# The decay stage and the main stage of a state-space block put into one stage, with shared buffers and PSUM banks

**Profile.** How to read it: one execution, slowest core, us unless ns; L and a number is a source line. 1 busy time by engine, 2 the same in 40 slices (tenths; PEclk the granted TensorE clock), 3 DMA queues, 4 the chain that set the end, 5 groups by cost and what they waited for, 6 DMA issues and landing times.

```text
span 1997.8 us, 34425 instructions
## 1 busy us (share of the span) xinstructions
PE 1883.5 (94%) x13044; PEld 1511.7 (76%) x13044; DVE 1375.3 (69%) x2197; ACT 693.0 (35%) x1119; POOL 537.8 (27%) x372
## 2 busy tenths in 40 slices
PE   0687999999999999999999999999889999999998
PEld 0556778788777878778777878778767888888886
DVE  8957888788788888888788887888643333333335
ACT  1755333333333333333333333333442111211114
POOL 6760333333333333333333333333100000000000
PEclk9998999999999999999999999999889999999999
DMA  1622211111111111211211211210000001000102
GB/s 42 142 53 71 55 50 51 53 50 49 50 55 49 50 50 41 63 50 38 61 55 38 61 50 41 60 50 34 11 22 22 22 22 32 22 22 22 32 1 85
DMA packets 52017, 91.10 MB, mean 46 GB/s; under 512 B 15760, under 2 KB 16656, under 8 KB 51728
## 3 DMA queue, kind: packets, MB, share of 16 engines
q1 hardware_dynamic: 51856, 88.90, 15.0%
HBM read 74.72 MB, written 5.77 MB: 40 GB/s over the span
## 4 chain that ended last, share of the span: by engine, by line
PE 88%; DVE 2%; issue 1%; ACT 0%; POOL 0%; DMA 0%; ACTq 0%; DVEq 0%; POOLq 0%
PE pg L420 26%; PE po L1375 19%; PE ph L420 17%; PE trY L420 9%; PE po L1427 9%; PE trY L1360 4%; PE trY L1341 3%; PE ph L1303 1%; DVE nm_st L1079 0%; DVE acc L1077 0%; PE y L1314 0%; POOL M L1266 0%; ACT acc L923 0%; DVE hlo L1083 0%; PE trY L1322 0%
## 5 line engine op out<-in xcount | busy, mean ns | idle before, releaser
L1266 POOL TENSOR_TENSOR M<-Z,G 128x512 f32<-128x512 f32 x128 | 164.5, 1285 | 824.5 <-DVE Z L1130 824.5
L420 PE MATMUL pg<-hhi,whi 128*128 128x512 f32 x768 | 314.4, 409 | 3.9 <-DVE hlo L1083 3.9
L420 PE MATMUL pg<-hhi,wlo 128*128 128x512 f32 x768 | 302.8, 394 | 0.0
L420 PE MATMUL pg<-hlo,whi 128*128 128x512 f32 x768 | 301.6, 393 | 0.0
L1149 DVE SCALAR_TENSOR_TENSOR cv<-ph,par_j,cv 128x506 f32<-128x506 f32 (+2 forms) x384 | 285.5, 743 | 12.3 <-ACT cv L967 3.2
L1091 DVE TENSOR_TENSOR dec<-sg,trY 128x512 f32<-128x512 f32 x64 | 44.0, 688 | 278.8 <-PE trY L420 278.8
L420 PE MATMUL ph<-hhi,whi 128*128 128x512 f32 x512 | 200.8, 392 | 3.0 <-DMA one<-in_eye 3.0
L420 PE MATMUL ph<-hhi,wlo 128*128 128x512 f32 x512 | 201.1, 393 | 0.0
L420 PE MATMUL ph<-hlo,whi 128*128 128x512 f32 x512 | 200.6, 392 | 0.0
L967 ACT ACTIVATE cv<-ph,par_j 128x512 f32<-128x512 f32 x128 | 99.7, 779 | 252.3 <-PE ph L420 252.3
L983 ACT ACTIVATE hs<-cv 128x512 f32<-128x512 f32 x128 | 80.8, 631 | 281.0 <-DVE cv L1149 281.0
(11 more groups left out here) (222 smaller groups left out, 3500.4 us busy)
## 6 DMA issues: line engine op xcount, KB each, us to landing
dec<-decay SPq DMA_DIRECT2D x256, 128.0 KB, 2.9
stage<-in_w_mix SPq DMA_DIRECT2D x32, 516.0 KB, 4.3
Vs<-V SPq DMA_DIRECT2D x64, 128.0 KB, 2.3
wost<-in_w_out SPq DMA_DIRECT2D x16, 512.0 KB, 4.0
stage<-in_w_ffn SPq DMA_DIRECT2D x16, 512.0 KB, 3.5
wost<-in_w_down SPq DMA_DIRECT2D x8, 512.0 KB, 3.7
out<-acc SPq DMA_DIRECT2D x3, 1024.0 KB, 4.2
x<-in_x SPq DMA_DIRECT2D x1, 1024.0 KB, 5.0
```

The costliest lines, as they stand in the source:

```text
L420: mm = nc.tensor.matmul(out, w_of(w, k), h_of(h, k), start=(k == 0 and n == 0), stop=(k == KE - 1 and n == 2))
L1266: tt(M[:], Z[:], g.G[:, CP * tb:CP * tb + CP, :].unsqueeze(1).to_broadcast([P, 2, CP, CHUNK]), ALU.mult).then_inc(s["M"], 1)
```

**Starting point.**

- time, median of 3 (lowest, highest): 2001.51 us (2000.97, 2003.49)
- profiled execution: time, span: 1999.61 us, 1997.8 us
- TensorE busy, VectorE busy: 1883.5 us (94%), 1375.3 us (69%)
- chain that ended last: TensorE 88%, VectorE 2%

**Reference program.**

```python
proj = h @ W_in.T                       # gate 4096 | hidden 4096 | B 128, C 128 | dt 64
h_BC = silu(causal_conv4(hidden | B | C))
dt = softplus(dt + dt_bias);  At = -exp(A_log) * dt          # 64 heads
A_cum = cumsum(At) inside chunks of 64 tokens                 # the "decays"
M  = (C . B per chunk, "G") * exp(segsum(At))
Y  = M @ (hidden * dt) + decay of the chunk's state + D * hidden
yn = norm_w * rmsnorm(Y * silu(gate));  h = layernorm(h + yn @ W_out.T)
h  = layernorm(h + (silu(h @ Wg.T) * (h @ Wu.T)) @ Wd.T)
```

**Change tried.**

`phase_decays` is gone; its instructions stand at the head of each engine's stream in `phase_main`. Its working values (`vals`) lie in `acc`, which is not zeroed any more: the first pair's sums are copied into it. The cells use four PSUM banks of the main stage (`pb`) instead of two of their own; the convolution reads the bank itself, so the copy `raw` falls away and a bank is held until its convolution is done. Order on each engine: the first unit's two projections come behind the eighth cell and the turned decays, the chunk products G behind those, the copies of G behind the first unit's convolution. On VectorE the cells' convolutions 2 and 3 move behind the decay chain. The first weights of the output projection are loaded early. Core of the diff (new lines that only move are left out):

```diff
-def phase_decays(nc, d, g):
...
+        in_acc = g.acc[:].rearrange("p t e -> p (t e)").rearrange("p (i t h) -> p i t h", t=TT, h=HEADS)
+        vals = {n: in_acc[:, i] for i, n in enumerate(("xb", "ex", "un", "ln", "dt", "a", "z0"))}
+        pb = [po[0][:], po[1][:], y[:], trY[:, 1, :]]
+        pe_t = [ph[0][:], pg[:]]
...
             sp.dma_start(one[:, 0, :], d["eye64"]).then_inc(s["eye"], 16)
+            load_wo(0)
...
+            sp.wait_ge(dcs["out"], 80)
+            load_dec(0)
             load_dtz(0)
-            load_dec(0)
-            load_wo(0)
...
+            def take(n):
+                act.wait_ge(bcs["ph"], n + 1)
+                nc.scalar.activation(cells(n), cells_in(n), ACT.Identity,
+                                     bias=bpar[:, n % 2, 4:5], scale=bpar[:, n % 2, 3:4]).then_inc(bcs["cv0"], 1)
...
+            take(7)
+            for n in range(2 * NT):
+                act.wait_ge(bcs["conv"], 3 * n + 3)
+                nc.scalar.activation(cells(n), cells(n), ACT.Silu).then_inc(bcs["bc"], 1)
...
-                tt(g.acc[:, n, :], g.acc[:, n, :], po[m % 2][:], ALU.add).then_inc(s["acc"], 1)
+                if at < CP * NT:
+                    nc.vector.tensor_copy(g.acc[:, n, :], po[m % 2][:]).then_inc(s["acc"], 1)
+                else:
+                    tt(g.acc[:, n, :], g.acc[:, n, :], po[m % 2][:], ALU.add).then_inc(s["acc"], 1)
...
+            conv(0)
...
+            conv(1)
...
+            stt(vals["a"], vals["dt"], 0.0, A[:].unsqueeze(1).to_broadcast([P, TT, HEADS]), ALU.max, ALU.mult).then_inc(dcs["d"], 1)
+            conv(2)
+            conv(3)
+            for h2 in range(2):
+                ts(packed[:, :, 0, :, h2, :], by_head(vals["dt"])[:, :, :, :, h2], 0.0, None, ALU.max).then_inc(dcs["d"], 1)
...
+            conv(4)
+            dve.wait_ge(dcs["eT"], NT)
+            nc.vector.memset(eT[:, :, :, :, 0], 0.0).then_inc(dcs["zero"], 1)
+            for n in range(5, 2 * NT):
+                conv(n)
             for k in range(UNITS + 3):
...
+                if k == 0:
+                    for n in range(NT):
+                        dve.wait_ge(bcs["G"], n + 1)
+                        for q in range(2):
+                            rows = slice(64 * q, 64 * q + 64)
+                            nc.vector.tensor_copy(g.G[rows, CP * n:CP * n + CP, :],
+                                                  pb[n].rearrange("p (c m) -> p c m", c=CP)[rows, :, 64 * q:64 * q + 64]).then_inc(bcs["Gc"], 1)
...
+            def project_cells(n):
+                i, tb = n % 2, n // 2
+                if n < 4:
+                    pe.wait_ge(dcs["xT"], (n + 2) % 4 + 1)
+                else:
+                    pe.wait_ge(bcs["cv0"], n - 3)
+                    pe.wait_ge(bcs["conv"], 3 * (n - 4) + 3)
...
+            for n in range(1, 6):
+                project_cells(n)
+            pe.wait_ge(dcs["d"], A_READY)
...
+            project_cells(6)
+            pe.wait_ge(dcs["x"], 7)
+            turn_decays(0)
+            turn_decays(1)
+            project_cells(7)
+            turn_decays(2)
+            turn_decays(3)
             for k in range(UNITS + 3):
...
                     project(k, 1, pg[:]).then_inc(s["Ag"], 1)
+                    if k == 0:
+                        for n in range(NT):
+                            cell_products(n)
```

More of the change, by code:

```diff
@@ L422, in split_matmuls @@
     return mm
-def phase_decays(nc, d, g):
[L427 to L583, removed]
-            ts(t["un"][:], t["ex"][:], 1.0, None, ALU.add).then_inc(s_d, 1)
-            dve.wait_ge(s_d, 2)
-            stt(t["dt"][:], t["un"][:], -1.0, t["ex"][:], ALU.add, ALU.subtract).then_inc(s_d, 1)
-            conv(2)
-            conv(3)
-            dve.wait_ge(s_x, 6)
-            dve.wait_ge(s_d, 3)
-            tt(t["dt"][:], t["dt"][:], t["z0"][:], ALU.mult).then_inc(s_d, 1)
-            dve.wait_ge(s_d, 4)
-            tt(t["ln"][:], t["ln"][:], t["dt"][:], ALU.subtract).then_inc(s_d, 1)
-            dve.wait_ge(s_d, 5)
-            stt(t["dt"][:], t["xb"][:], 0.0, t["ln"][:], ALU.max, ALU.add).then_inc(s_d, 1)
-            dve.wait_ge(s_d, 6)
-            dve.wait_ge(s_neg, 1)
-            stt(t["a"][:], t["dt"][:], 0.0, A[:].unsqueeze(1).to_broadcast([P, TT, HEADS]), ALU.max, ALU.mult).then_inc(s_d, 1)
-            conv(4)
-            for h2 in range(2):
-                ts(packed[:, :, 0, :, h2, :], t["dt"][:].rearrange("p (t c) (j h) -> p j t c h", t=NT, h=2)[:, :, :, :, h2],
-                   0.0, None, ALU.max).then_inc(s_d, 1)
-            dve.wait_ge(s_x, 9)
-            dve.wait_ge(s_msk, 16)
-            for h2 in range(2):
-                ts(packed[:, :, 1, :, h2, :], t["z0"][:].rearrange("p (t c) (j h) -> p j t c h", t=NT, h=2)[:, :, :, :, h2],
-                   msk[:, P:P + 1], None, ALU.add).then_inc(s_d, 1)
-            conv(5)
-            dve.wait_ge(s_eT, NT)
-            nc.vector.memset(eT[:, :, :, :, 0], 0.0).then_inc(s_zero, 1)
-            conv(6)
-            conv(7)
-            for n in range(NT):
-                dve.wait_ge(s_G, n + 1)
-                for q in range(2):
-                    rows = slice(64 * q, 64 * q + 64)
-                    nc.vector.tensor_copy(g.G[rows, CP * n:CP * n + CP, :],
-                                          ph[n % 2][:].rearrange("p (c m) -> p c m", c=CP)[rows, :, 64 * q:64 * q + 64]).then_inc(s_Gc, 1)
-        @block.gpsimd
-        def _(pool):
-            nc.gpsimd.memset(g.acc[:], 0.0).then_inc(s_acc, 1)
-            for j in range(2):
-                pool.wait_ge(s_whi, 2 * j + 2)
-                nc.gpsimd.tensor_tensor(g.wlo[j][:], g.stage[:, 0:2 * E], g.whi[j][:].bitcast(F32), ALU.subtract).then_inc(s_wlo, 1)
-        @block.tensor
-        def _(pe):
-            for tb in range(NT):
-                wait(pe, s_xT, tb - 1)
-                split_matmuls(nc, pd[tb % 2][0:HEADS, :], whi, wlo, g, wd,
-                              lambda h, k: h[:, k, TBW * tb:TBW * tb + TBW]).then_inc(s_pd, 1)
-            def project(n):
-                i, tb = n % 2, n // 2
-                wait(pe, s_cv0, n - 1)
-                wait(pe, s_raw, n - 1)
-                split_matmuls(nc, ph[n % 2][:], whi, wlo, g, lambda x, k: wk(x, i, k),
-                              lambda h, k: h[:, k, TBW * tb:TBW * tb + TBW]).then_inc(s_ph, 1)
-            project(0)
-            for tb in range(NT):
-                pe.wait_ge(s_xT, tb + 1)
-                for c in range(CP):
-                    mm = nc.tensor.transpose(pm[tb // 2][:, CP * (tb % 2) + c, :], xT[:, tb, P * c:P * c + P],
-                                             g.ident[0:HEADS, 0:HEADS])
-                mm.then_inc(s_tx, 1)
-            for n in range(1, 2 * NT):
-                project(n)
-            pe.wait_ge(s_d, A_READY)
-            pe.wait_ge(s_msk, 16)
-            for n in range(2):
-                nc.tensor.matmul(pm[n][:].rearrange("p t h -> p (t h)"), msk[:, 0:P],
-                                 t["a"][:, 8 * n:8 * n + 8, :].rearrange("p t h -> p (t h)"), start=True, stop=True).then_inc(s_pm, 1)
-            pe.wait_ge(s_x, 7)
-            for tb in range(NT):
-                wait(pe, s_eT, tb - 1)
-                for c in range(CP):
-                    mm = nc.tensor.transpose(pe_t[tb % 2][0:HEADS, P * c:P * c + P], t["ex"][:, CP * tb + c, :], g.ident[:])
-                mm.then_inc(s_pt, 1)
-            pe.wait_ge(s_cv0, 2 * NT)
-            for n in range(NT):
-                pe.wait_ge(s_bc, 2 * n + 2)
-                wait(pe, s_Gc, 2 * n - 2)
-                for c in range(CP):
-                    at = slice(P * (CP * n + c), P * (CP * n + c + 1))
-                    mm = nc.tensor.matmul(ph[n % 2][:, P * c:P * c + P], BC[:, 0, at], BC[:, 1, at], start=True, stop=True)
-                mm.then_inc(s_G, 1)
@@ L699, in phase_main @@
         wst = g.stage[:, 0:2 * E + NPAR]
+        with ExitStack() as early:
+            BC = early.enter_context(nc.sbuf_tensor("BC", [P, NT, 2, TBW], F32))
+            packed = early.enter_context(nc.sbuf_tensor("packed", [P, NJ, 2, NT, 2, CP], F32))
+            eT = early.enter_context(nc.sbuf_tensor("eT", [HEADS, 2, NT, CP, CHUNK], F32))
         whi = [*g.whi, sb("whi2", [P, 2 * E], F32R)]
         wlo = [*g.wlo, sb("wlo2", [P, 2 * E], F32R)]
-        par = g.par
-        wost = sb("wost", [P, 2, E])
         two = lambda x: x.rearrange("p (m n) -> p m n", m=2)
@@ L706, in phase_main @@
         wolo = [two(g.w2lo[:, 0:2 * E]), sb("wolo1", [P, 2, E], F32R)]
+        ys = [sb(f"ys{i}", [P, 4, TBW], F32R) for i in range(2)]
+        par = g.par
+        wost = sb("wost", [P, 2, E])
         dtz = sb("dtz_j", [P, 2, 2, 2, NT, 2 * CP])
@@ L715, in phase_main @@
         M = sb("M", [P, 2, CP, CHUNK])
-        ys = [sb(f"ys{i}", [P, 4, TBW], F32R) for i in range(2)]
         sq = sb("sq", [P, TBW])
@@ L735, in phase_main @@
             "po", "acc")}
+        bpar = sb("bc_par", [P, 2, NPAR])
```

(191 more changed lines are left out.)

**Outcome.** New time over old: 0.9967, so close to no change.

| | before | changed |
|---|---|---|
| median | 2002.54 us | 1995.23 us |
| lowest, highest of 6 | 2000.97, 2003.60 | 1993.90, 1997.17 |
| profiled execution: time, span | 1999.61, 1997.8 | 1997.17, 1995.4 |

The ratio is 0.9967, with a 95% interval of 0.9957 to 0.9978: 7.3 us faster by the medians. The two profiled executions are only 2.4 us apart; the one of the changed kernel took 1.9 us more than its median, the one of the kernel before 2.9 us less than its own.

A forecast was written before the change was run, and what follows sets the result against it. The prediction took TensorE to bound the kernel, unbroken from 190 us on; a first scan 6.8 us earlier, less 0.5 us for the clock, gave about 6.3 us less: 1995.2 us, range 1990.0 to 1999.0.

The forecast's parts named there:

- That TensorE never stops from 190 us on: TensorE, 88% of the chain of waits, runs without pause from 190 us, so what is gained ahead is kept.
- The copies instead of sums, and the zeroing left out: On VectorE off the path, as is the cleared accumulator: worth nothing.
- That VectorE's serial stream sets the start of the unbroken work: Up to the first unit's scan, at 189.80 us before, VectorE's stream stays serial; the first Y follows through M.
- The size of the lead: First unit's scan on VectorE starts near 183 us instead of 189.80, 6.8 us earlier.
- the chain that ends with the decay values: Decay values ready at 155.9 us instead of 161.9: two convolutions (4.6 us) behind them, about 1.4 us off ScalarE's path.
- the wait for the turned decays: VectorE's waiting ahead of the first scan, estimated at 2.5 us.
- The rest of VectorE's work up to the scan: Convolutions, packed writes, weight remainder, eight copies of G and small ones before the first scan: 23.1 us.
- The clock: TensorE pauses for decay values, last cell and first M lower the granted clock: 0.5 us taken off the gain.
- The way to the other side: New pauses halve the clock over some 12 us of TensorE's work, 153 to 186 us: 2007 us; slower 0.08.

**Why the prediction was right, and where its sum was not.**

**The main cause.** The kernel became faster because TensorE makes the first unit's two projections while it would otherwise wait for the last SiLU of the cells (the B and C blocks), so that VectorE gets its input earlier and reaches earlier the first unit's scan, which M and the first Y follow. From 200 to 1400 us TensorE was then busy for 1200.00 us, so the lead stays: the last scan of the stage still came 2.3 us earlier (1400.9 us against 1403.2). With only the chunk products G put back ahead of these projections, in the otherwise unchanged joined kernel, it took 1999.65 us against 1995.28 us, and the first scan started at 190.6 us against 186.4 us. That is 4.4 of the 6.3 us that separate the changed kernel from the kernel before (2001.54 us) in the same comparison. The remaining 1.9 us (0.2 to 3.6 by the interval of the ratio) came with joining, and their cause stays open. They can lie in the loads that no longer stand behind a stage boundary: in the two-stage kernel, the first output weights loaded first and one wait of TensorE dropped gave 3.0 us (1.2 to 4.8). How much of this is at work in the joined kernel was not isolated.

**That TensorE never stops from 190 us on** is not exact: from 1400 to 1500 us it was busy for 86.3 us before and 85.7 us after. What the change gained ahead passed through this stretch: 2.3 us at the last scan before it, 2.4 us at the end of the two profiled spans.

**The copies instead of sums, and the zeroing left out**, were put at nothing. Right: alone they gave a ratio of 1.0004 (0.9995 to 1.0013), and a copy takes 681 ns where a sum takes 679.

**That VectorE's serial stream sets the start of the unbroken work**: right. With the 3.6 us of copies of G taken over by ScalarE the scan started 3.6 us earlier and the kernel took 1992.85 us, 2.4 us less than the changed kernel beside it.

**The size of the lead: wrong by half.** The sum put the first scan near 183 us, 6.8 us earlier. It started at 186.56 us, 3.2 us earlier. Two terms were mis-sized.

The first is the chain that ends with the decay values, put at 155.9 us; they came at 158.8. Of these 2.9 us, 2.0 are one operation that took 3.25 us instead of 1.23, while GpSimd subtracted at the same time. With that subtraction moved, the operation took 1.23 us and the kernel 1993.43 us, 1.9 us less than the changed kernel beside it. The other 0.9 us lie at the head of the chain, where VectorE needs exponentials from ScalarE. The exponentials and VectorE's next operation, before and then in the changed kernel:

```profile
153.62 1.06 ACT L542 ACTIVATE dc_z<-dc_ln 128x1024 f32<-128x1024 f32 x1
156.86 1.22 DVE L592 TENSOR_TENSOR dc_dt<-dc_dt,dc_z 128x1024 f32<-128x1024 f32 x1
```

```profile
150.68 1.06 ACT L783 ACTIVATE acc<-acc 128x1024 f32<-128x1024 f32 x1
151.77 1.23 DVE L1000 TENSOR_TENSOR acc<-acc 128x1024 f32<-128x1024 f32 x1 [2.34 <-ACT acc L783]
```

The sum took off 6.0 us here, 4.6 for two convolutions that now stand behind the chain and 1.4 on ScalarE. The operation started 5.1 us earlier. Before, the exponentials were ready 2.2 us ahead of it, so only 2.2 of the 4.6 us stood in the way; without the convolutions VectorE waits 2.3 us for the exponentials, which came 2.9 us earlier.

The second term is the wait for the turned decays (transposed by TensorE), estimated at 2.5 us; it took 4.0. TensorE worked at 1.2 GHz through most of 158 to 165 us (0.80 granted in 155 to 160 us, 0.52 in 160 to 165). From the decay values to the last turned decay it took 12.9 us here. With G copied by ScalarE 1.00 and 0.66 were granted in these two windows, with the subtraction moved 0.75 and 0.91, and it took 11.7 us in both. The rest of VectorE's work up to the scan, put at 23.1 us, took 22.4.

**The clock: put at 0.5 us against the change, and it worked both ways.** In the profiled execution of the changed kernel it took back 1.1 us of the lead: behind TensorE's 2.7 us wait for the first M, 0.50 was granted in 190 to 195 us, and the third M came 8.3 us after the second, against 7.2 us before, where 1.00 was granted. The wait alone doesn't decide it. With the subtraction moved TensorE also waited 2.7 us for the first M, but 1.00 was granted from 180 to 205 us and the third M came 7.2 us after the second.

Over all executions the clock seems to favour the change. Of six executions of the changed kernel four had a mean granted clock of 0.990 and two of 0.989; of sixteen of the kernel before eleven had 0.987 to 0.989. Executions of 0.990 took 1995.1 us after and 1999.2 us before (medians of four), 4.1 us apart, while the medians of all are 6.3 us apart. So, as an estimate, about 2 us of the measured gain go with the granted clock. The mean clock doesn't fix the time, though: with the output weights loaded first in the two-stage kernel, executions of 0.990 took from 1996.71 to 2000.84 us. One place was seen. In an execution of 2001.70 us of the two-stage kernel with copies instead of sums, behind two waits of 6.3 and 3.0 us, the first six matmuls of the first unit's projections ran at the lower clock, at 0.63 us each behind the first, and the first scan came at 191.6 us; in the execution of 1999.61 us that the prediction had read, they took 0.39 to 0.40 us and the scan came at 189.8. That the filled waits are what raises the mean clock is argued from this, not shown; the two profiled executions, of 0.990 before and 0.989 after, don't show it.

The Trainium skill's page "TensorE: Matmul & The Clock Gate", Part 1, says that an idle array falls back to 1.2 GHz and that the same kernel runs a different number of matmuls at the lower rate at its start from one execution to the next. These traces agree as far as they go: behind the same 3.0 us wait, six matmuls at the lower rate in one execution and none in the other, in two kernels with the same work on TensorE.

**The time**, 1995.2 us against a measured 1995.23, was met by luck. The lead was overstated by 3.6 us, and against that stood a start value that didn't belong to the rows: the median of 2001.5 us, while the rows came from an execution of 1999.61 us. The two profiled executions, which are what the rows describe, differ by only 2.4 us, as the one of the changed kernel was 1.9 us above its own median.

**The way to the other side**, every new pause lowering the clock over some 12 us of TensorE's work and making the kernel slower, was there in kind but not in size: the stretch behind the first pause lengthened the wait for the turned decays by about 1.2 us (12.9 against 11.7), and the one behind the second cost 1.1 us, not 12.

**What to carry to other kernels.**

Where one engine bounds a tuned kernel, look at the seam between its stages: find the first operation of the next stage that holds that engine, follow the serial stream that leads to it, and put independent work of the next stage into the seam's waits. Sum along the stream that is serial, but when work is taken out of it, look for what the next operation then waits for, and where GpSimd works beside an operation of VectorE, allow for VectorE standing still until it is done (3.25 us instead of 1.23 here). And before a median is set against rows, see whether the profiled execution is a typical one: here that of the kernel before was 2 to 3 us below its median and that of the changed kernel 1.9 us above, together more than half of the gain. Single traces also differ where nothing was changed: from the last scan of the stage to the end, the eight traces took 592.8 to 595.3 us.

**What the hardware showed.**

VectorE stood still while GpSimd worked, rather than sharing with it. VectorE's operation of two inputs in SBUF began at 154.29 us, while GpSimd's subtraction ran from 153.59 to 156.45 us (2.86 us); it ended at 157.54 us, 1.1 us after the subtraction, which is about its whole time when alone (1.23 us). GpSimd lost time as well: a subtraction of the same shape at 138.48 us, with VectorE idle, took 2.37 us. The Trainium skill's page "SBUF — State Buffer", section "SBUF: two separate sides", says that the two engines share a port pair as an exclusive lock, held for a whole instruction, when VectorE has two SBUF inputs against a GpSimd operation that reads SBUF, or runs in a 2-port mode. The run with the subtraction moved fits this: the delay moved with it, to the packed writes (3.36 us instead of 1.14). These have one SBUF input, and no run here shows whether they run in a 2-port mode.
